# Moving the second half of a modulation among the start's maxima in an attention kernel

### What is the reference?

```python
mod = (_silu(L0_c) @ L0_wmod).reshape(1, 6, 1, 128)
sa, ca, ga, sb, cb, gb = (mod[:, i] for i in range(6))
ga = (2 * (ga >= 0) - 1) * jnp.maximum(jnp.abs(ga), 0.25)      # gb likewise
h = _layernorm(x) * (1 + ca) + sa
x = x + ga * attention(h, W_qkv, W_out)                        # 2048 tokens, 16 heads of 64
h = _layernorm(x) * (1 + cb) + sb
x = x + gb * experts(h, Wg, W1, W2, W3)                        # 8 experts, the top 2
```

### What was edited?

The later modulation is made in bank 6, once VectorE has copied `bk0` out of it. Its two column products stand behind the start's unit 4, its two row products behind unit 5. ScalarE takes the result in the start, behind the third whole copy, and no longer behind the second step's high part. The fill of `m1`, in the same bank, waits for that. The first later fill (`q2`), in bank 7, now waits for VectorE's take of the first queries.

```diff
-MODS2_BANK = START_FILLS["q0"]
+MODS2_BANK = START_FILLS["bk0"]
...
@@ ScalarE, start
             whole_copy(2)
+            later_modulation()
             query_key_weights(slice(1, 2), filled_by("m0")[:, 0:2 * P], act_took)
...
@@ ScalarE, steps
                 if s == 1:
-                    later_modulation()
                     values_modulation()
...
@@ TensorE
-            def later_modulation():
+            def later_columns():
                 bank = psum[:, MODS2_BANK, :]
-                pe.wait_ge(dve_took, dve_takes.index("q0") + 1)
+                pe.wait_ge(dve_took, dve_takes.index("bk0") + 1)
                 pe.wait_ge(wmod_in[1], 16)
-                pe.wait_ge(c_wide_ok, 1)
                 for n, part in enumerate((3, 4)):
                     pe.matmul(bank[:, n:n + 1], wmod[:, part * P:(part + 1) * P], silu_c[:, 1:2], start=True, stop=True)
+
+            def later_rows():
+                bank = psum[:, MODS2_BANK, :]
+                pe.wait_ge(c_wide_ok, 1)
                 for n, part in enumerate((2, 5)):
                     ins = pe.matmul(bank[:, P * (n + 1):P * (n + 2)], c_wide[:, :], wmod[:, part * P:(part + 1) * P],
                                     start=True, stop=True)
                 ins.then_inc(mods2_filled, 1)
...
@@ later_fill
                 if n == 0:
-                    pe.wait_ge(mods2_taken, 1)
+                    pe.wait_ge(dve_took, dve_takes.index("q0") + 1)
...
@@ TensorE, start
             for u in range(4, START_UNITS):
                 maximum(u)
+                if u == 4:
+                    later_columns()
+                if u == 5:
+                    later_rows()
             bank = fill("m0")
             pe.wait_ge(wq_in[1], 16)
             pe.wait_ge(dve_took, dve_takes.index("bk0") + 1)
             query_key_weights(bank, range(1, 2)).then_inc(filled, 1)
             bank = fill("m1")
+            pe.wait_ge(mods2_taken, 1)
             query_key_weights(bank, range(2, 4)).then_inc(filled, 1)
...
@@ TensorE, steps
-                if s == 1:
-                    later_modulation()
```

### What does the profiler show before the change?

One profiled execution on the slowest core, in us unless ns is written; L12 is line 12 of the kernel. 1 busy time (PEld: TensorE's weight loads), 2 busy tenths in 40 slices (PEclk: granted clock), 3 DMA queues, 4 the chain that ended last, 5 costly groups with the idle time before them and its releaser, 6 DMA issues.

```text
span 273.8 us, 5258 instructions; the slowest of 8 cores (273.1 to 274.1 us)
## 1 busy us (share of the span) xinstructions
PE 267.9 (98%) x1487; PEld 230.8 (84%) x1487; DVE 205.6 (75%) x354; ACT 174.0 (64%) x218; POOL 103.1 (38%) x156
## 2 busy tenths in 40 slices
PE   7989999999999999999999999999999999999996
PEld 7868999998788888888888888888888889998885
DVE  6988867686878587878887898988888654476771
ACT  2676784567566667667656766666666768665761
POOL 7749998940020000000000899999500000024510
PEclk9999999999999999999999999999999999999999
DMA  6930000000000000000059000000000000000000
GB/s 157 283 83 1 0 2 0 4 0 2 0 0 4 0 0 1 3 0 0 2 159 298 7 0 0 0 4 0 1 2 0 1 2 0 2 0 4 0 1 19
DMA packets 3874, 7.16 MB, mean 26 GB/s; under 512 B 620, under 2 KB 2440, under 8 KB 3464
## 3 DMA queue, kind: packets, MB, share of 16 engines
q1 hardware_dynamic: 3560, 6.70, 8.8%
q10 hardware_dynamic: 288, 0.13, 0.2%
HBM read 6.69 MB, written 0.13 MB: 25 GB/s over the span
## 4 chain that ended last, share of the span: by engine, by line
PE 97%; issue 1%; ACT 1%; POOL 0%; POOLq 0%; ACTq 0%
PE psum L1313 11%; PE psum L1436 11%; PE psum L1478 11%; PE psum L1433 11%; PE psum L1437 11%; PE psum L1468 11%; PE psum L1469 11%; PE psum L1387 3%; PE psum L1187 2%; PE psum L1208 1%; PE psum L1214 1%; PE psum L1544 1%; PE psum L1547 1%; PE psum L1545 1%; PE psum L1563 1%; PE psum L1375 1%
## 5 line engine op out<-in xcount | busy, mean ns | idle before, releaser
L957 DVE TENSOR_REDUCE max_parts<-psum 128x1 f32<-128x512 f32 x128 | 86.8, 689 | 31.0 <-PE psum L1313 28.7
L795 ACT ACTIVATE probs<-psum 128x1024 f32<-128x1024 f32 x63 | 64.7, 1028 | 60.9 <-PE psum L1437 59.5
L381 DVE TENSOR_TENSOR p_low<-probs,p_high 128x1024 fp32r<-128x1024 f32 x58 | 74.6, 1286 | 10.3 <-ACT p_high L800 9.5
L800 ACT CAST p_high<-probs 128x1024 fp32r<-128x1024 f32 x63 | 66.2, 1051 | 9.6 <-PE psum L1478 1.3
L1433 PE MATMUL psum<-q_low,zt_high 128*128 128x512 f32 (+1 forms) x160 | 58.3, 364 | 0.0
L1436 PE MATMUL psum<-q_high,zt_high 128*128 128x512 f32 (+1 forms) x160 | 55.7, 348 | 0.0
L1437 PE MATMUL psum<-q_high,zt_low 128*128 128x512 f32 (+1 forms) x160 | 55.6, 347 | 0.0
L1468 PE MATMUL psum<-p_high,zv_high 128*128 128x512 f32 (+1 forms) x160 | 53.5, 347 | 0.0
L1469 PE MATMUL psum<-p_high,zv_low 128*128 128x512 f32 (+1 forms) x160 | 53.4, 347 | 0.0
L1313 PE MATMUL psum<-zt_high,q_high 128*128 128x512 f32 x128 | 50.9, 400 | 0.9 <-ACT probs L703 0.3
L1478 PE MATMUL psum<-p_low,zv_high 128*128 128x512 f32 (+1 forms) x160 | 40.5, 351 | 0.0
(11 more groups left out here) (164 smaller groups left out, 312.3 us busy)
## 6 DMA issues: line engine op xcount, KB each, us to landing
w<-w_dram SPq DMA_DIRECT2D x3, 1024.0 KB, 10.6
x<-x_dram SPq DMA_DIRECT2D x4, 256.0 KB, 4.5
wv<-wv_dram SPq DMA_DIRECT2D x1, 512.0 KB, 8.9
wout_pairs<-wout_dram SPq DMA_DIRECT2D x2, 256.0 KB, 9.2
wmod<-wmod_dram SPq DMA_DIRECT2D x1, 256.0 KB, 5.8
wk<-wk_dram SPq DMA_DIRECT2D x1, 256.0 KB, 7.5
wq_t<-wq_t_dram SPq DMA_DIRECT2D x1, 256.0 KB, 7.5
wk<-wk_dram SPq DMA_DIRECT2D x1, 192.0 KB, 6.0
```

The costliest lines, as they stand in the source:

```text
L381: engine.tensor_tensor(p_low[:, s % SLOTS, :], probs[:, s % 2, :], p_high[:, s % SLOTS, :].bitcast(F32), ALU.subtract).then_inc(low_ok[by], 1)
L795: act.activation(probs[:, s % 2, :], psum[:, SCORE + 2 * (s % 2):SCORE + 2 * (s % 2) + 2, :] .rearrange("p a n -> p (a n)"), ACT.Exp, scal ...
L800: act.copy(p_high[:, s % SLOTS, :], probs[:, s % 2, :]).then_inc(high_ok, 1)
L957: dve.tensor_reduce(max_parts[:, g % 2, n:n + 1], aux_bank(work), AX_X, ALU.max).then_inc(aux_taken, 1)
```

### What were the times without the change?

| | |
|---|---|
| time, median of 3 runs | 276.14 us (275.96 to 276.89) |
| span of the profiled execution, from its first to its last instruction (page) | 273.8 us |
| spans of the 8 cores | 273.1 to 274.1 us |
| granted TensorE clock, of each core | 0.999 to 1.000 of full speed |
| TensorE busy / its weight loads | 267.9 us (98%) / 230.8 us (84%) |
| VectorE, ScalarE, GpSimd busy | 205.6 us (75%), 174.0 us (64%), 103.1 us (38%) |
| chain that ended last | TensorE 97% |

### What was expected?

The prediction took TensorE, 98% busy over the span, to bound the kernel where the change acts. Its terms, -0.89 + 0.1 + 0.05, summed to about -0.75 us: 275.4 us, range 274.9 to 276.3.

### Did it help?

Run time stayed within half a per cent, down by 0.45%.

| | before | after |
|---|---|---|
| time, median | 276.14 us | 275.14 us (275.05 to 275.22, 4 runs) |
| ratio of the two, with 95% interval | | 0.9955 (0.994 to 0.997) |
| span of the profiled execution | 273.8 us | 273.5 us, in a run of 275.15 us |
| spans of the 8 cores, mean | 273.66 us | 272.70 us |
| span of the slowest core | 274.1 us | 273.5 us |

A forecast was written before the change was run, and what follows sets the result against it.

The forecast's parts named there:

- Taken away, 0.89 us: Second step into third: the later modulation's matmuls (0.81 us) and a slow first score matmul leave TensorE's queue, -0.89 us.
- Given back by VectorE: Third step's third maximum: VectorE's low part until 29.14 and two banks keep it from going 0.9 us earlier, +0.1 us.
- Added in the start, 0.05 us: Start's last maxima: the moved matmuls fill TensorE's waits for banks while VectorE reduces, delaying it 0.05 us.
- ScalarE's take in the start: Start: three ScalarE instructions, about 0.5 us, end near 20.2, as the second key-query fill begins; its wait nearly free.
- The strongest way to a slower kernel: Start: neither matmuls (0.89) nor ScalarE's instructions (0.5) find a gap; 1.39 us come in where 0.89 go, 276.6 us.
- The sum: Whole kernel: -0.89 + 0.1 + 0.05, about -0.75 us, giving 275.4 us.
- The class: Whole kernel's time: faster by over 0.3% (under 275.3 us) 0.44, within 0.3% 0.46, slower by over 0.3% 0.10.

### Why the time fell, and where the prediction was right and wrong

The main cause is shown. TensorE hardly waits in the steps, so four matmuls that left the second step took 0.89 us off its queue (the stretch from the first scores to the first value product fell from 6.78 to 5.89 us on the mean of eight cores). In their new place in the start they and ScalarE's take cost 0.04 us, and behind the gain 0.18 us came back. With the same matmuls made again in the second step of the changed kernel the stretch was 6.78 us again and the time that of the kernel before (ratio 1.0003, 0.9991 to 1.0014).

- **Taken away, 0.89 us.** The prediction took it off the second step's queue: the pace of the four matmuls and of the slow first score matmul behind them. Measured 0.89: right.
- **Given back by VectorE.** The prediction said that a low part on VectorE holds the reductions, and so one of the two banks of the maxima. The mechanism was right, and the term was mis-sized: counted 0.1 us, measured 0.18 (the stretch behind the first value product rose from 1.90 to 2.08 us). The prediction gave no working for its 0.1. One time that a sum of this kind needs is that from the end of a reduction to the load that waits for its bank: on the slowest core after, the reduction that started at 29.20 us and takes 0.69 ends at 29.89, and the load starts at 30.10, 0.21 us later, while the last product ahead of it started at 29.86. With that reduction on half its columns the stretch was 1.90 us again.
- **Added in the start, 0.05 us.** Right: from VectorE's first reduction to the first scores it took 6.88 to 6.89 us on seven of eight cores before (7.05 on one) and 6.93 to 6.97 on seven after (6.89 on one), 0.04 us more in the mean. VectorE reduces a unit in 0.61 us, and before the change the loads of the last units had each stood idle for 0.41 us at that pace; the matmuls went into these waits for banks. With the matmuls put into the start of the old kernel alone, without ScalarE's take, the stretch was 6.88 to 6.94 us and the time unchanged (ratio 0.9997, 0.9985 to 1.0009).
- **ScalarE's take in the start.** It was to end near 20.2 us, about when the fill that has to wait for it begins, and so to be nearly free. It ended at 20.20 on the slowest core, and that fill's first load stood idle for 0.21 us until 20.31. The 0.04 us of the start, given above, hold this wait too: nearly free, as forecast. The strongest way to a slower kernel (276.6 us) needed both this and the matmuls to be exposed, and neither was. That ScalarE no longer had this work in the second step gave nothing either: with its three instructions run again there, the third exp came 0.36 us later, TensorE's stretch stayed at 5.90 us and the time below that of the kernel before (ratio 0.997, 0.9954 to 0.9985).
- **The sum.** -0.75 us was forecast. The parts that the change can reach add to -0.89 + 0.18 + 0.04 - 0.05 = -0.72 us in the mean of the cores; the last is the stretch from the first product of the later queries to the end (242.40 against 242.45 us), and no run shows a cause for it. Two variants in which the matmuls stay out of the second step, measured over many executions, agree: the mean span of the cores was shorter than the old kernel's by 0.59 us with ScalarE's instructions run again in the second step, and by 0.83 us with the one reduction halved, which gives the 0.18 us back (each to about 0.13 us).
- **What the sum does not hold.** The measured medians differ by 1.00 us (0.8 to 1.7 by the interval), so some 0.3 us more than the parts. In the mean of the cores VectorE's first reduction, ahead of the moved work, began 0.25 us earlier in the profiled execution of the new kernel (15.38 against 15.63 us). But the time is that of the slowest core, where it began at 16.16 us in both and the span fell by 0.6 us (274.1 to 273.5). So it is not shown that an early start made the rest, and its cause stays open, with three executions of the old kernel and four of the new.
- **The class.** The prediction gave a little more to "within 0.3%" (0.46) than to "faster by over 0.3%" (0.44); measured was 0.45% faster. The parts that are shown make 0.26%, just inside that line, and the unexplained rest carried the time over it, so the side on which it fell is in part luck. In the two variants named above the ratio to the kernel before was 0.997 (0.9954 to 0.9985) and 0.9964 (0.9943 to 0.9986), with both intervals across the line.

The Trainium skill, page "Perfetto Trace Analysis", section "Optimization Strategy", advises to take the most contended engine, find the gaps between its pieces and see what ends each. The traces here agree: by busy share TensorE was at 98% in both kernels, and the 0.89 us came from filling its gaps in the start. The same page of the Trainium skill, section "Matmuls", has independent matmul groups rotate through different PSUM banks so that their evacuation overlaps. The traces agree as far as VectorE keeps up: with two banks in the steps, the third maximum of the third step had to wait for VectorE once TensorE came to it 0.8 us earlier, and 0.18 us showed.

### What carries over to other kernels?

When one engine sets the end, look for the places where it waits all the same (here for banks, in the start) and move small work there, if its inputs are ready that early, from a stretch where the engine never waits. The gain is the length of the work in the dense stretch, by the pace from start to start (0.89 us here) and not by the sum of its rows (0.50 + 0.69 us). Then follow the engine that did not get faster: work that now comes earlier meets it, and counting a wait for a bank takes the release as well, 0.21 us here. For an effect of 0.3%, marks in the timeline, taken on every core, tell in one execution what the time alone tells only in many. Choose the marks well: from TensorE's first maximum the start hid a cost of 0.04 us, and from VectorE's first reduction, which sets the pace there, it showed.

### What did the runs show of the hardware?

- From the first scores on, stretches repeat to a few hundredths of a microsecond on every core: 6.77 to 6.79 us to the first value product in the old kernel, 5.86 to 5.91 in the new. From VectorE's first reduction to the fill `m0`, the second of the key-query weights, all six kernels took 3.66 to 3.75 us.
- What scatters is the start ahead of that: TensorE's first maximum came between 13.68 and 15.21 us and VectorE's first reduction 1.03 to 1.90 us behind it, which is more than the whole gain.
- A weight load that waited for a bank started 0.21 us behind the end of the reduction that freed it (29.89 to 30.10 us on the slowest core of the new kernel).
- A lower granted clock went with a longer time. From the first product of the later queries to the end, the cores of the die at a clock of 0.988 to 0.990 took 244.42 to 244.57 us in the four variants, and those of the die at 0.996 to 0.997 took 243.05 to 243.30 us. The old and the new kernel, profiled apart from these at 0.999 to 1.000, took 242.36 to 242.56 us.
